# Rotary attention with a mixture of experts: who casts q and k, into how many buffers, and in which step each projection runs

## The chip, the cores and the metric

The kernel runs on one core of one Trainium2 chip. The metric is the time of one execution on the device in microseconds, the median of several. Engines go by the profile's names: PE is the matrix engine and PEld its weight load, DVE the vector engine, ACT the scalar engine, POOL GpSimd, and SP the engine that only issues DMAs here.

## The reference

The input is x of 8 batches, 512 tokens and 128 channels. One layer of attention with 16 heads of 64 and a causal mask comes first, then a mixture of 8 experts.

```python
x = x + attn(_layernorm(x))          # q, k, v = x@Wq+bq, x@Wkv+bkv; rope on q and k; 16 heads of 64
#   scores = q k^T / sqrt(64), causal; softmax; probs v; @Wo + bo
x = x + ffn(_layernorm(x))           # shared geglu + the geglu of the one expert with the largest logit
```

Everything is float32 in and out. The kernel reaches the precision by splitting operands into a high and a low part and adding up three products.

## The kernel before, in words

The attention comes first. A **group** is four heads; there are 4 groups in a batch and so 32 in the run, numbered g. A group is worked off in 12 **steps** t = 0 to 11: for each of its four heads three units of query rows (rows 0 and 1, row 2, row 3 of the four 128-row blocks, with the key blocks that the mask leaves). Every engine has an order of work written out by hand, and semaphores tie the engines together.

In a step PE turns the probabilities of the next step (L918), multiplies the scores of three steps ahead (L906, with the mask added by L909), does one extra piece of work, a **chunk**, and multiplies probabilities by values (L932). DVE takes the row maxima of the scores (L653) and the low part of the turned probabilities (L659). ACT does the exponentials (L484) and the high part (L492). POOL has no work in a step; it works once per group.

The chunks of a group go through two banks of PSUM in turn (ps_m), and a chunk waits until the bank has been read by the chunk two before. SLOT_OF (L49) says in which step each chunk runs. QB is the second half of q for group g+1, and V01 and V23 are the values of g+1. QA, KA and KB are the first half of q and both halves of k for group g+2. OT0 and OT1 turn the output of g, WO multiplies it by the output weights (half of it in the step before its slot), and BACK turns the sum back in the second group of a batch (hg = 1). LNT turns the next batch's normalised x, LN2 the normalised x for the experts, and LG is the router's product.

A group's q and k take this way. ACT adds the bias to QA, KA and KB (L463, L469), and DVE does QB's product at step 0 (L612). POOL multiplies by cosine and sine (L370, L377) and adds (rotate, L385). ACT casts the rotated k and q to the high part (`high`, L456), k at step 2 and q at step 4, in its own order of work. POOL subtracts for the low parts (k_low L390, q_low L395). SP then issues 16 DMAs, four for each head (L281, L285), that bring the parts from `halves` into `stack`, from which PE takes the scores. The scores of the next group begin at step 9, as they are three steps ahead. There is one buffer `halves`: ACT waits before its cast until all DMAs of the group before have landed (L455). In hg = 1 POOL also normalises twice: norm_rows for the next batch, between k_low and q_low, and norm2_rows for the experts, after q_low.

After the attention comes the mixture (the function of that name), which the change does not touch.

Of the kernel before, what the change touches and what calls it, by code (L numbers as in the profile page):

```python
# [48 lines left out]
SLOT_OF = {QB: 0, OT0: 1, OT1: 2, LG: 3, BACK: 3, V01: 4, V23: 5, LNT: 6, WO: 7, QA: 8, KA: 9, KB: 10, LN2: 11}  # L49
# [39 lines left out]
def attention(nc, ctx, x, wqk, wv, wo, bqk, bv, bo, tables, x_res, xn2, logits, xt2_all, zeros_to, consts):  # L89
# [8 lines left out]
    w_raw = sb("aw_raw", [P, NG * (4 * P + GW)], F32)  # L98
# [33 lines left out]
    xt_hi = sb("xt_hi", [P, SEQ], F16)  # L132
    xt_lo = sb("xt_lo", [P, SEQ], F16)
# [37 lines left out]
    with ExitStack() as pctx:  # L171
# [80 lines left out]
        def _(sp):  # L252
# [16 lines left out]
            def stack_head(G, h):  # L269
# [8 lines left out]
                for ab in range(2):  # L278
                    src = halves[HALF * h:HALF * (h + 1), ab, :, :].bitcast(F32)
# [41 lines left out]
        def _(pool):  # L321
# [65 lines left out]

            def k_low(G):
                pool.wait_ge(rhi, 2 * G + 1)
                nc.gpsimd.tensor_tensor(halves[:, :, 3, :], rot[:, 0, :, :], halves[:, :, 0, :].bitcast(F32),  # L390
                                        ALU.subtract).then_inc(rlo, 1)

            def q_low(G):
                pool.wait_ge(rhi, 2 * G + 2)
                nc.gpsimd.tensor_tensor(halves[:, :, 2, :], rot[:, 1, :, :], halves[:, :, 1, :].bitcast(F32),  # L395
                                        ALU.subtract).then_inc(rlo, 1)
# [25 lines left out]
            rotate(1, 0)  # L422
            for b in range(BATCH):
                batch(b, b == BATCH - 1)
# [3 lines left out]
        def _(act):  # L428
# [3 lines left out]
            nc.scalar.activation(squares[:, 0:NG * (4 * P + GW)], w_raw[:, :], ACT.Square, accum_out=w_sum[:, 0:1]).then_inc(wsum, 1)  # L432
# [6 lines left out]
            def xt_high(b, at):  # L439
                m, bank = at  # L440
                act.wait_ge(chunk, m + 1)
                nc.scalar.copy(xt_hi[:, :], ps_m[:, bank, :]).then_inc(xt_h, 1)
# [7 lines left out]
            def high(G, kq, first):  # L450

                act.wait_ge(radd, 2 * G + kq + 1)
                if not first:
                    for h in range(GROUP):
                        act.wait_ge(stacked[h], 64 * G)  # L455
                nc.scalar.copy(halves[:, :, kq, :], rot[:, kq, :, :]).then_inc(rhi, 1)  # L456
# [44 lines left out]
            def batch(b, last):  # L501
                for hg in range(NG):
                    tail = last and hg == NG - 1
                    G = NG * b + hg + 1
                    for t in range(STEPS):
# [8 lines left out]
                        if not tail:  # L514
                            for c in range(2):
                                if t == SLOT_OF[(V01, V23)[c]]:
                                    v_first(G, c, (hg + 1) % 2, chunk_at(b, hg, (V01, V23)[c]), False)
                            if t == 2:
                                high(G, 0, False)
                            if t == 4:  # L520
                                high(G, 1, False)
                        if t == SLOT_OF[QA] and not (last and hg >= NG - 2):
                            q_bias(G + 1, (hg + 2) % NG, chunk_at(b, hg, QA))
                        for kind in (KA, KB):
                            if t == SLOT_OF[kind] and not (last and hg >= NG - 2):
                                k_bias(G + 1, kind, (hg + 2) % NG, chunk_at(b, hg, kind), False)
                        if hg == 1 and t == SLOT_OF[LN2]:
                            xt2_copy(b, chunk_at(b, hg, LN2))
                        if hg == 2 and not last and t == SLOT_OF[LNT]:
                            xt_high(b + 1, chunk_at(b, hg, LNT))  # L530
# [17 lines left out]
            high(0, 0, True)  # L548
            for ab in range(2):
                k_bias(1, ab, 1, first_chunk(8 + ab), False)  # L550
            high(0, 1, True)
# [14 lines left out]
        def _(dve):  # L566
# [35 lines left out]
            def xt_low(b, bank):  # L602
                dve.wait_ge(xt_h, b + 1)
                nc.vector.tensor_tensor(xt_lo[:, :], ps_m[:, bank, :], xt_hi[:, :], ALU.subtract).then_inc(xt_l, 1)
# [97 lines left out]
            def batch(b, last):  # L702
                for hg in range(NG):
                    tail = last and hg == NG - 1
                    g = NG * b + hg
                    for t in range(STEPS):
# [10 lines left out]
                        if t == SLOT_OF[QB] and not tail:  # L717
                            q_products(g + 1, 1, (hg + 1) % NG, chunk_at(b, hg, QB), False)
# [952 lines left out]
```

## Time and profile before

| | |
|---|---|
| median of 3 runs | 1139.05 us (1132.92 to 1139.93) |
| the profiled execution | 1135.83 us, of which its span 1134.0 us |
| busy share of the span | PE 84%, PEld 65%, DVE 73%, ACT 67%, POOL 64% |
| mean granted clock of PE | 0.940 |
| DMAs from halves to stack | 512 of 192 KB, 3.9 us from issue to landing |

A busy share is an average over the attention and the mixture. PE's ends are modelled, so a busy PE is not PE at its peak. Times in the views are counted from the span's start.

### The profile page before, as it was taken

The page shows a single profiled execution, that of the slowest core. Times are in us where ns is not written, and L with a number is a line of the kernel's source. Part 1 is how long each engine was busy: PE and PEld are TensorE (multiplying, and loading weights), DVE is VectorE, ACT ScalarE, POOL GpSimd, SP SyncE. Part 2 cuts the span into 40 slices and gives each one's busy share as a digit, 9 for nine tenths or more (in the row PEclk, how much of TensorE's full clock was granted, in tenths as well). Part 3 has the DMA queues.
Part 4 walks back from the last instruction along what each step waited for, and adds up shares of the span by engine and source line. Part 5 has one row for each costly group of instructions (what it writes and reads, how often), then busy time and mean ns, then how long its engine had stood idle before and what let it go on. Part 6 is the DMA issues. An engine that isn't in the chain of part 4 may idle for free. (4 is left out here: it accounts for less than half of the span.)

```text
span 1134.0 us, 25932 instructions
## 1 busy us (share of the span) xinstructions
PE 949.8 (84%) x9149; PEld 734.8 (65%) x9149; DVE 826.1 (73%) x1735; ACT 762.5 (67%) x1932; POOL 722.9 (64%) x451
## 2 busy tenths in 40 slices
PE   3578998888898989889898989898986588879995
PEld 1456766666676766667666767666664466558884
DVE  5767888778787867776786878787876677636663
ACT  4467887778688868777786888787874356524442
POOL 3458667667776676585677767756740286746664
PEclk9689999999899989998998999999998599879998
DMA  6785555666565555556665655566660344212220
GB/s 231 154 161 131 114 112 121 149 140 142 126 142 118 113 131 116 126 125 139 130 145 116 149 115 114 131 129 139 142 152 19 139 148 123 79 44 61 70 62 13
DMA packets 71694, 136.38 MB, mean 120 GB/s; under 512 B 13168, under 2 KB 32502, under 8 KB 71312
## 3 DMA queue, kind: packets, MB, share of 16 engines
q1 hardware_dynamic: 68048, 128.39, 50.3%
q0 software_dynamic: 3520, 6.32, 1.9%
q8 instruction: 77, 1.26, 0.5%
q14 instruction: 49, 0.40, 0.1%
HBM read 20.85 MB, written 11.70 MB: 29 GB/s over the span
## 5 line engine op out<-in xcount | busy, mean ns | idle before, releaser
L653 DVE TENSOR_REDUCE negmax<-ps_s 128x1 f32<-128x128 f32 (+3 forms) x512 | 236.9, 483 | 146.6 <-PE ps_s L909 144.8
L906 PE MATMUL ps_s<-stack 128*128 128x128 f32 (+3 forms) x1024 | 265.8, 362 | 67.8 <-DMA stack<-halves 56.8
L484 ACT ACTIVATE probs<-ps_s,negmax 128x128 f32<-128x128 f32 (+3 forms) x512 | 270.0, 533 | 63.8 <-DVE negmax L653 62.5
L659 DVE TENSOR_TENSOR pt_lo<-ps_pt,pt_hi 128x384 f16<-128x384 f32 (+1 forms) x384 | 228.6, 595 | 42.0 <-ACT pt_hi L492 42.0
L918 PE MATMUL ps_pt<-ident,probs 128*128 128x128 f32 x1280 | 222.5, 289 | 25.2 <-ACT probs L484 24.0
L492 ACT CAST pt_hi<-ps_pt 128x384 f16<-128x384 f32 (+1 forms) x384 | 198.9, 518 | 2.3 <-PE ps_pt L918 1.9
L906 PEld LDWEIGHTS ps_s<-stack 128*128 128x128 f32 x1024 | 149.9, 198 | 76.7 <-DMA stack<-halves 65.5
L370 POOL TENSOR_TENSOR prod<-k_half,rope 128x1024 f32<-128x1024 f32 x64 | 151.6, 2387 | 70.7 <-ACT k_half L463 70.6
L932 PEld LDWEIGHTS ps_o<-v_parts,pt_hi 128*128 128x128 f16 x2560 | 147.8, 99 | 75.0 <-DVE pt_lo L659 26.4
L932 PE MATMUL ps_o<-v_parts,pt_hi 128*128 128x64 f16 x2560 | 166.5, 194 | 13.4 <-DVE pt_lo L659 13.1
L385 POOL TENSOR_TENSOR rot<-prod 128x1024 f32<-128x1024 f32 x62 | 147.0, 2387 | 20.9 <-DVE prod L612 16.1
L918 PEld LDWEIGHTS ps_pt<-ident,probs 128*128 128x128 f32 x1280 | 137.4, 144 | 33.1 <-ACT probs L484 30.6
L932 PE MATMUL ps_o<-v_parts,pt_lo 128*128 128x64 f16 x1280 | 154.5, 194 | 0.0
L377 POOL TENSOR_TENSOR prod<-qa_half,rope 128x1024 f32<-128x1024 f32 x30 | 70.6, 2352 | 102.1 <-ACT qa_half L469 102.1
L932 PEld LDWEIGHTS ps_o<-v_parts,pt_lo 128*128 128x128 f16 x1280 | 117.3, 99 | 0.0
L484 ACT ACTIVATION_READ_ACCUMULATOR probs<-ps_s,negmax 128x1 f32 x512 | 105.6, 206 | 0.0
L463 ACT ACTIVATE k_half<-ps_m,bqk_s 128x512 f32<-128x512 f32 x64 | 44.6, 697 | 87.2 <-PE ps_m L816 87.2
L395 POOL TENSOR_TENSOR halves<-rot,halves 128x1024 fp32r<-128x1024 f32 x31 | 73.3, 2365 | 40.9 <-ACT halves L456 40.9
L909 PE MATMUL ps_s<-causal,ident_b 128*128 128x128 bf16 x512 | 97.7, 232 | 0.0
L390 POOL TENSOR_TENSOR halves<-rot,halves 128x1024 fp32r<-128x1024 f32 x31 | 73.3, 2364 | 23.7 <-ACT halves L456 23.7
L909 PEld LDWEIGHTS ps_s<-causal,ident_b 128*128 128x128 bf16 x512 | 40.4, 100 | 62.6 <-issue 56.6
L456 ACT CAST halves<-rot 128x1024 fp32r<-128x1024 f32 x64 | 66.9, 1045 | 12.3 <-DMA stack<-halves 11.1
(185 smaller groups left out, 1992.6 us busy)
## 6 DMA issues: line engine op xcount, KB each, us to landing
stack<-halves SPq DMA_DIRECT2D x512, 192.0 KB, 3.9
w_raw<-w_experts_dram SPq DMA_DIRECT2D x8, 768.0 KB, 4.9
routed<-zero_row SPq DMA_DIRECT2D x1, 2515.5 KB, 20.0
rows<-routed SPq DMA_DIRECT2D x39, 64.5 KB
xn<-xn_t SPq DMA_DIRECT2D x9, 256.0 KB, 4.3
xt_all<-xt SPq DMA_DIRECT2D x9, 256.0 KB, 4.0
rope<-rope_dram SPq DMA_DIRECT2D x1, 2048.0 KB, 9.6
xt_raw<-xt_all SPq DMA_DIRECT2D x8, 256.0 KB, 4.5
```

The costliest lines, as they stand in the source:

```text
L370: nc.gpsimd.tensor_tensor(prod[:, 0, ab, :, :], k_half[:, ab:ab + 1, :].broadcast_to([P, 2, SEQ]), rope[:, 0, ab, :, :], ALU.mult).then_in ...
L385: nc.gpsimd.tensor_tensor(rot[:, kq, :, :], prod[:, kq, 0, :, :], prod[:, kq, 1, :, :], ALU.add).then_inc(radd, 1)
L390: nc.gpsimd.tensor_tensor(halves[:, :, 3, :], rot[:, 0, :, :], halves[:, :, 0, :].bitcast(F32), ALU.subtract).then_inc(rlo, 1)
L395: nc.gpsimd.tensor_tensor(halves[:, :, 2, :], rot[:, 1, :, :], halves[:, :, 1, :].bitcast(F32), ALU.subtract).then_inc(rlo, 1)
L484: last = nc.scalar.activation(probs[u][:, cols], ps_s[:, j % 2, cols], ACT.Exp, bias=negmax[:, par, i, h:h + 1], accum_out=rowsum[:, par, ...
L492: nc.scalar.copy(pt_hi[u][:, :, :].rearrange("p k q -> p (k q)"), ps_pt[:, j % 2, 0:len(UNITS[u]) * P]).then_inc(pthi, 1)
L653: last = nc.vector.tensor_reduce(negmax[:, par, i, h:h + 1], ps_s[:, j % 2, cols], AX_X, ALU.max, negate=True)
L659: nc.vector.tensor_tensor(pt_lo[u][:, :, :].rearrange("p k q -> p (k q)"), ps_pt[:, j % 2, 0:len(UNITS[u]) * P], pt_hi[u][:, :, :].rearran ...
L906: nc.tensor.matmul(ps_s[:, j % 2, cols], st[:, part, q0:q0 + P], st[:, 0, 0:w], start=(cols.start == 0 and part == 1), stop=False, skip_gr ...
L909: last = nc.tensor.matmul(ps_s[:, j % 2, cols][:, i * P:(i + 1) * P], ident_b[:, :], causal[:, :], start=False, stop=True, skip_group_chec ...
L918: last = nc.tensor.transpose(ps_pt[:, j % 2, k * P:(k + 1) * P], probs[u][:, k * P:(k + 1) * P], ident[:, :])
L932: last = nc.tensor.matmul(out, pt[:, blk, :], v_parts[:, par, v, k, h * DHEAD:(h + 1) * DHEAD], start=(k == 0 and pt is pt_hi[u] and v == ...
```

## The change

- `halves` becomes two buffers, one for even and one for odd groups. The raw weights `w_raw`, used only at the start, lie in the second of them.
- POOL casts the high parts of q and k (from group 1 on); ACT casts only those of group 0. POOL's wait for landed DMAs is for the group two before.
- POOL's order for group G = g+1 is now: rotate q, high q, q_low, (norm_rows in hg = 0), first product of q for G+1, (norm2_rows in hg = 1), products of k for G+1, rotate k, high k, k_low for G+1. So k of G+1 is finished before q of G+1 is begun.
- QA, KA and KB move from steps 8, 9, 10 to 4, 5, 6; V01 and V23 from 4, 5 to 9, 10; WO from 7 to 8; LNT from step 6 of hg = 2 to step 7 of hg = 1; LG from step 3 to step 11. xt_hi and xt_lo get two buffers, one per batch in turn.

```diff
-SLOT_OF = {QB: 0, OT0: 1, OT1: 2, LG: 3, BACK: 3, V01: 4, V23: 5, LNT: 6, WO: 7, QA: 8, KA: 9, KB: 10, LN2: 11}
+SLOT_OF = {QB: 0, OT0: 1, OT1: 2, BACK: 3, LNT: 7, QA: 4, KA: 5, KB: 6, WO: 8, V01: 9, V23: 10, LN2: 11, LG: 11}
...
-    kinds += {1: [BACK, LN2], 2: [LG] if last else [LG, LNT]}.get(hg, [])
+    kinds += {1: [BACK, LN2] if last else [BACK, LN2, LNT], 2: [LG]}.get(hg, [])
...
-    w_raw = sb("aw_raw", [P, NG * (4 * P + GW)], F32)
...
-    xt_hi = sb("xt_hi", [P, SEQ], F16)
-    xt_lo = sb("xt_lo", [P, SEQ], F16)
+    xt_hi = sb("xt_hi", [P, 2, SEQ], F16)
+    xt_lo = sb("xt_lo", [P, 2, SEQ], F16)
...
-    halves = sb("halves", [P, 2, 4, SEQ], F32R)
+    halves = [sb(f"halves{i}", [P, 2, 4, SEQ], F32R) for i in range(2)]
...
+    w_raw = halves[1][:, :, :, :].rearrange("p a k s -> p (a k s)").bitcast(F32)[:, 0:NG * (4 * P + GW)]
...
+            def high(G, kq):
+
+                pool.wait_ge(radd, 2 * G + kq + 1)
+                if G == 1:
+                    pool.wait_ge(wsplit, len(w_pieces))
+                if G > 1:
+                    for h in range(GROUP):
+                        pool.wait_ge(stacked[h], 64 * (G - 1))
+                nc.gpsimd.tensor_copy(halves[G % 2][:, :, kq, :], rot[:, kq, :, :]).then_inc(rhi, 1)
...
                 rotate(G, 1)
-                k_low(G)
+                high(G, 1)
+                q_low(G)
                 if norm is not None:
                     norm_rows(norm)
-                q_low(G)
+                if next_k:
+                    q_first(G + 1)
                 if norm2 is not None:
                     norm2_rows(norm2)
                 if next_k:
-                    q_first(G + 1)
                     k_products(G + 1)
                     rotate(G + 1, 0)
+                    high(G + 1, 0)
+                    k_low(G + 1)
...
-                        group_work(NG * b + hg + 1, b + 1 if hg == 1 and not last else None,
+                        group_work(NG * b + hg + 1, b + 1 if hg == 0 and not last else None,
...
             k_products(1)
             rotate(1, 0)
+            high(1, 0)
+            k_low(1)
...
-            def high(G, kq, first):
+            def high(G, kq):
 
                 act.wait_ge(radd, 2 * G + kq + 1)
-                if not first:
-                    for h in range(GROUP):
-                        act.wait_ge(stacked[h], 64 * G)
...
-                            if t == 2:
-                                high(G, 0, False)
-                            if t == 4:
-                                high(G, 1, False)
...
-                        if hg == 2 and not last and t == SLOT_OF[LNT]:
-                            xt_high(b + 1, chunk_at(b, hg, LNT))
+                        if hg == 1 and not last and t == SLOT_OF[LNT]:
+                            xt_high(b + 1, chunk_at(b, hg, LNT, last))
```

## Rows read from the trace of the kernel before

**Rows 1.** Windows: the attention; us, each engine's busy us (instructions), clock, DMA.
```profile
53.00:864.00 811.00, 715.96 (x7919) 548.66 (x7918) 623.58 (x1333) 626.39 (x1685) 550.36 (x273) 0.97 0.60 130
```

**Rows 2.** Waits, 53 to 864 us: who for whom, total us, times, longest.
```profile
PE ps_s L906 <- DMA stack<-halves: 56.8, 32, 5.7
PE ps_pt L918 <- ACT probs L484: 24.0, 24, 2.3
PE ps_o L932 <- DVE pt_lo L659: 12.5, 48, 0.5
...
POOL halves L395 <- ACT halves L456: 40.9, 24, 2.5
POOL halves L390 <- ACT halves L456: 23.7, 31, 2.0
...
ACT halves L456 <- DMA stack<-halves: 11.1, 19, 1.7
```

**Rows 3.** Waits of SP's queue in the same stretch.
```profile
SPq L281 <- POOL halves L395: 349.8, 31, 15.7
SPq L281 <- PE ps_s L909: 12.7, 32, 1.0
```

**Rows 4.** Timeline of one hand-over: POOL, SP, PE; start, us, [idle before, releaser].
```profile
418.01 2.37 POOL L385 TENSOR_TENSOR rot<-prod 128x1024 f32<-128x1024 f32 x1 [0.32 <-issue]
420.93 2.37 POOL L390 TENSOR_TENSOR halves<-rot,halves 128x1024 fp32r<-128x1024 f32 x1 [0.55 <-ACT halves L456]
424.96 2.37 POOL L395 TENSOR_TENSOR halves<-rot,halves 128x1024 fp32r<-128x1024 f32 x1 [1.67 <-ACT halves L456]
...
427.36 0.54 SPq L281 DMA_DIRECT2D stack<-halves  x1
...
433.45 0.72 PE L906 MATMUL ps_s<-stack 128*128 128x128 f32 x4 [1.20 <-DMA stack<-halves]
```

**Rows 5.** Timeline of the same hand-over in a group with hg = 1.
```profile
494.10 2.37 POOL L385 TENSOR_TENSOR rot<-prod 128x1024 f32<-128x1024 f32 x1
...
502.84 2.37 POOL L395 TENSOR_TENSOR halves<-rot,halves 128x1024 fp32r<-128x1024 f32 x1
...
510.79 1.23 PE L906 MATMUL ps_s<-stack 128*128 128x128 f32 x4 [3.27 <-DMA stack<-halves]
```

**Rows 6.** Windows: one plain group, and the stretch after that last wait.
```profile
440.00:464.10 24.10, 21.55 (x251) 16.43 (x248) 19.03 (x38) 19.61 (x54) 16.46 (x8) 1.00 0.58 126
...
510.80:517.50 6.70, 6.70 (x39) 4.65 (x40) 2.82 (x7) 2.46 (x7) 2.83 (x2) 0.52 0.98 214
```

**Rows 7.** Timeline: ACT's cast of k at step 2, and PE behind it.
```profile
444.48 1.05 ACT L456 CAST halves<-rot 128x1024 fp32r<-128x1024 f32 x1
445.44 0.68 ACT L484 ACTIVATE probs<-ps_s,negmax 128x512 f32<-128x512 f32 x1
...
446.26 0.65 PE L918 MATMUL ps_pt<-ident,probs 128*128 128x128 f32 x4 [0.63 <-ACT probs L484]
```

**Rows 8.** Groups of POOL's instructions by form; xcount | busy us, mean ns.
```profile
L1196 POOL TENSOR_TENSOR we<-w_raw,we 128x256 fp32r<-128x256 f32 x48 | 39.8, 863 | 14.7 <-ACT we L1258 14.6
...
L325 POOL MEMSET o_sb<- 128x1024 f32 x1 | 0.9, 947 | 0.0
```

**Rows 9.** Groups of DVE and ACT instructions in the attention, 53 to 864 us.
```profile
L456 ACT CAST halves<-rot 128x1024 fp32r<-128x1024 f32 x62 | 64.8, 1045 | 11.2 <-DMA stack<-halves 11.1
...
L681 DVE TENSOR_TENSOR ot_lo<-ps_m,ot_hi 128x512 f16<-128x512 f32 x64 | 43.5, 680 | 0.0
L646 DVE SCALAR_TENSOR_TENSOR v_parts<-ps_m,v_parts 128x512 f16<-128x512 f32 x62 | 42.7, 688 | 2.0 <-ACT v_parts L476 0.8
L670 DVE TENSOR_TENSOR o_sb<-ps_o,recip 128x512 f32<-128x512 f32 x62 | 42.5, 686 | 1.1
L612 DVE SCALAR_TENSOR_TENSOR prod<-ps_m,bqk_s,rope 128x1024 f32<-128x1024 f32 x30 | 38.2, 1274 | 0.0
```

**Rows 10.** Timeline of the start: POOL, DVE and the first scores.
```profile
32.91 3.20 POOL L385 TENSOR_TENSOR rot<-prod 128x1024 f32<-128x1024 f32 x1
...
33.84 3.35 DVE L641 SCALAR_TENSOR_TENSOR wqk_lo<-aw_raw,up,wqk_hi 128x1024 f16<-128x1024 f32 x1
...
40.72 1.28 DVE L787 SCALAR_TENSOR_TENSOR wo_lo<-xn,up,wo_hi 128x1024 f16<-128x1024 f32 x1 [0.73 <-ACT wo_hi L555]
...
42.24 1.19 PE L906 MATMUL ps_s<-stack 128*128 128x128 f32 x4 [10.12 <-DVE wo_lo L787]
```

More of the change, by code:

```diff
@@ L278, in stack_head @@
                 for ab in range(2):
[L279 removed]
+                    src = halves[G % 2][HALF * h:HALF * (h + 1), ab, :, :].bitcast(F32)
                     dst = stack[h][HALF * ab:HALF * (ab + 1), :, :].bitcast(F32)
@@ L394, in q_low @@
                 pool.wait_ge(rhi, 2 * G + 2)
-                nc.gpsimd.tensor_tensor(halves[:, :, 2, :], rot[:, 1, :, :], halves[:, :, 1, :].bitcast(F32),
+                nc.gpsimd.tensor_tensor(halves[G % 2][:, :, 2, :], rot[:, 1, :, :], halves[G % 2][:, :, 1, :].bitcast(F32),
                                         ALU.subtract).then_inc(rlo, 1)
@@ L431, in _ @@
             squares = rot[:, :, :, :].rearrange("p k h s -> p (k h s)").bitcast(BF16)
-            nc.scalar.activation(squares[:, 0:NG * (4 * P + GW)], w_raw[:, :], ACT.Square, accum_out=w_sum[:, 0:1]).then_inc(wsum, 1)
+            nc.scalar.activation(squares[:, 0:NG * (4 * P + GW)], w_raw, ACT.Square, accum_out=w_sum[:, 0:1]).then_inc(wsum, 1)
             def w_high(k):
@@ L441, in xt_high @@
                 act.wait_ge(chunk, m + 1)
-                nc.scalar.copy(xt_hi[:, :], ps_m[:, bank, :]).then_inc(xt_h, 1)
+                nc.scalar.copy(xt_hi[:, b % 2, :], ps_m[:, bank, :]).then_inc(xt_h, 1)
             def xt2_copy(b, at):
@@ L603, in xt_low @@
                 dve.wait_ge(xt_h, b + 1)
-                nc.vector.tensor_tensor(xt_lo[:, :], ps_m[:, bank, :], xt_hi[:, :], ALU.subtract).then_inc(xt_l, 1)
+                nc.vector.tensor_tensor(xt_lo[:, b % 2, :], ps_m[:, bank, :], xt_hi[:, b % 2, :], ALU.subtract).then_inc(xt_l, 1)
             def q_products(G, ab, hg, at, first):
@@ L717, in batch @@
                         if t == SLOT_OF[QB] and not tail:
-                            q_products(g + 1, 1, (hg + 1) % NG, chunk_at(b, hg, QB), False)
+                            q_products(g + 1, 1, (hg + 1) % NG, chunk_at(b, hg, QB, last), False)
                         if not tail:
@@ L721, in batch @@
                                 if t == SLOT_OF[(V01, V23)[c]]:
-                                    v_low(g + 1, c, (hg + 1) % 2, chunk_at(b, hg, (V01, V23)[c])[1])
+                                    v_low(g + 1, c, (hg + 1) % 2, chunk_at(b, hg, (V01, V23)[c], last)[1])
                         for c in range(2):
@@ L729, in batch @@
                         if hg == 1 and t == SLOT_OF[BACK]:
-                            residual(b, chunk_at(b, hg, BACK))
+                            residual(b, chunk_at(b, hg, BACK, last))
                         if t == STEPS - 2:
@@ L741, in batch @@
                             ln_stats(b + 2, b + 1, stats, mv, ln)
-                        if hg == 2 and not last and t == SLOT_OF[LNT]:
-                            xt_low(b + 1, chunk_at(b, hg, LNT)[1])
+                        if hg == 1 and not last and t == SLOT_OF[LNT]:
+                            xt_low(b + 1, chunk_at(b, hg, LNT, last)[1])
             dve.wait_ge(in_x0, 16)
@@ L773, in _ @@
                 dve.wait_ge(rhi, kq + 1)
-                nc.vector.tensor_tensor(halves[:, :, 2 if kq else 3, :], rot[:, kq, :, :], halves[:, :, kq, :].bitcast(F32),
+                nc.vector.tensor_tensor(halves[0][:, :, 2 if kq else 3, :], rot[:, kq, :, :], halves[0][:, :, kq, :].bitcast(F32),
                                         ALU.subtract).then_inc(rlo, 1)
@@ L847, in bank_read, with project_qk, project_v, project @@
                     pe.wait_ge(lgd, b + 1)
-            def project_qk(kind, hg, bank):
-                split3(ps_m[:, bank, :], wqk_hi[:, hg, kind, :], wqk_lo[:, hg, kind, :], xt_hi[:, :], xt_lo[:, :]).then_inc(chunk, 1)
-            def project_v(c, hg, bank):
+            def project_qk(kind, hg, bank, x):
+                split3(ps_m[:, bank, :], wqk_hi[:, hg, kind, :], wqk_lo[:, hg, kind, :], xt_hi[:, x, :], xt_lo[:, x, :]).then_inc(chunk, 1)
+            def project_v(c, hg, bank, x):
                 for u in range(2):
                     t = 2 * c + u
-                    last = split3(ps_m[:, bank, u * GW:(u + 1) * GW], xt_hi[:, t * P:(t + 1) * P], xt_lo[:, t * P:(t + 1) * P],
+                    last = split3(ps_m[:, bank, u * GW:(u + 1) * GW], xt_hi[:, x, t * P:(t + 1) * P], xt_lo[:, x, t * P:(t + 1) * P],
                                   wv_hi[:, hg, :], wv_lo[:, hg, :])
                 last.then_inc(chunk, 1)
-            def project(kind, hg, bank):
+            def project(kind, G, bank):
+                hg, x = G % NG, G // NG % 2
                 if kind <= QB:
-                    project_qk(kind, hg, bank)
+                    project_qk(kind, hg, bank, x)
                 else:
-                    project_v(0 if kind == V01 else 1, hg, bank)
+                    project_v(0 if kind == V01 else 1, hg, bank, x)
             def turn_x(b, xn, ln, bank):
@@ L940, in issue @@
                         pe.wait_ge(xt_l, b + 2)
-                    project(kind, (hg + 2) % NG, bank)
+                    project(kind, g + 2, bank)
                 elif kind in (QB, V01, V23):
-                    project(kind, (hg + 1) % NG, bank)
+                    project(kind, g + 1, bank)
                 elif kind in (OT0, OT1):
```

16 lines of the change are left out of this document (8 added, 8 removed).

## The prediction

> **What bounds the kernel now.** I read the windows first, for the stretch in which the change works. The attention takes 811 of the span's 1134 us, and in it PE is busy for 716 us, ACT for 626, DVE for 624 and POOL for 550 [rows 1]. PE is the bound and stands still for 95 us. Then the waits, to see what ends those 95 us: 56.8 are waits of the scores for the DMA into stack, once per group; 24.0 are waits of the turned probabilities for ACT's exponentials; 12.5 are waits of the values for DVE [rows 2]. That leaves under 2 us, so these three are the whole loss that shows as idle time.
>
> The timelines say why the scores wait. POOL rotates q at 418.01, subtracts for k at 420.93 and for q at 424.96, each time after a wait for ACT's cast; q_low ends at 427.33, SP issues at 427.36, and the scores start 6.1 us after that, PE having stood for 1.20 us [rows 4]. SP's queue agrees: it waits 349.8 us for q_low, and only 12.7 for PE to free a stack [rows 3]. So the chain from q to the scores is too long, not the DMA queue too full. With hg = 1, norm_rows stands before q_low: rotation to q_low's end takes 11.1 us instead of 9.3, and PE stands for 3.27 us [rows 5]. Right after that wait PE works for 6.7 us at a granted clock of 0.52, the lower level of 1.2 GHz, although it is busy all the time [rows 6].
>
> The 24 us at ACT: its cast of k takes 1.05 us at step 2 and the next exponential starts only behind it, for which PE waits 0.63 us [rows 7].
>
> **The change, part by part.**
>
> *The cast moves to POOL.* ACT loses 62 casts of 1045 ns, 64.8 us, and the 11.1 us that it waited for DMAs before them [rows 9, 2]. POOL gains 62 copies of 128x1024 whose price no row shows. The nearest are a memset of that size, which writes one stream in 947 ns [rows 8], and the subtraction, which reads two and writes one in 2.37 us [rows 4]. The copy reads one and writes one, so I take the middle, 1.66 us, and keep 0.95 and 2.37 as ends. One row points higher: a 128x256 tensor_tensor takes 863 ns [rows 8], which at four times the columns is 3.45 us. The Trainium skill, GPSIMD Engine Reference, section 4.1, has one-input operations at roughly line rate; at its 1.2 GHz that is, as an estimate, 0.85 us and a little more, and the sum below would then be some 5 us lower.
>
> *The chain from q to the scores.* From q's rotation on there are now rotation, copy and subtraction, all on POOL: 2.37 + 1.66 + 2.37 and two hand-overs of about 0.2 us make 6.8 us (6.1 to 7.5), where rows 4 show 9.3. That is 2.5 us earlier (1.8 to 3.2) against a mean wait of 56.8 / 32 = 1.8 us: plain groups are covered. With hg = 1 it is 4.3 us earlier against 3.27. But the normalisation, some 3.5 us, now lies in hg = 0 behind q_low, and POOL passes part of it on: it has nine instructions in a group, 7 x 2.37 + 2 x 1.66 and nine gaps of 0.1, 20.8 us, while a plain group without its waits is 21.55 us of PE [rows 6]. So hg = 0 runs over by up to 2.8 us, and hg = 1 begins its rotation late by so much. I leave 6 us of the wait standing (8 groups of 0.75): a gain of 50.8 us, with 30 and 56.8 as ends. The wait for buffers costs nothing: the group two before has landed a whole group earlier. SP issues the same DMAs in the same order. Those of head 3 may now wait at SP for its last scores at step 8, a wait that costs 0.4 us a time today [rows 3], but head 3 is used nine steps after head 0.
>
> *The clock.* At a mean of 0.97 the attention loses at most 0.03 x 811 = 24 us to the lower level [rows 1]; the one stretch I looked at comes straight behind the long wait and costs 6.7 x 0.48 = 3.2 us [rows 6]. Eight groups have hg = 1, and the first group waits longest (5.7 us). I take half, 12 us; ends 0 and 24.
>
> *ACT without casts.* The 24.0 us fall in steps where ACT has the cast of k. In hg = 0 DVE has statistics at step 3, in hg = 1 the residual, so another wait may come out there. I take 14 us; ends 7 and 24.
>
> *The chunks that move.* Each is the same PE work in another step; the bank that a chunk waits for is read within two steps on either plan. QA, KA and KB come to ACT at steps 4 to 6, in the place of two casts and two value copies. The router moves to step 11, its copy on DVE with it; LNT comes to hg = 1, where norm_rows has been done a group before. These I cost at nothing; PE's own queue hides them, and where DVE is late they add to the next term. The value chunks at 9 and 10 matter: v_low, 688 ns, lands on DVE just before the two normalisations (686), QB's product (1274) and the two ot_low (680), which run without idle time before them today [rows 9]. DVE's extra work from step 9 to 2 becomes 2 x 0.69 + 2 x 0.69 + 1.27 + 2 x 0.68 = 5.4 us in six steps, with one step to PE's lead of three to absorb it. I take 0.13 us a group, 4 us; ends 0 and half of all v_low, 21 us.
>
> *The start.* The new copy and k_low for group 1 run once the weights are split, beside DVE's wo_lo, which the first scores wait for [rows 10]. POOL and DVE slowed each other there: 3.20 us for a rotation, 3.35 for a split with two inputs from SBUF, against 2.37 and 1.28. I put 1.5 us on the path; ends 0 and 2.4. The Trainium skill, SBUF — State Buffer, section Who interferes with whom, says that such a pair shuts each other out for a whole instruction; by that the term is 2.4. It also says that a DVE instruction with one SBUF input does not contend, and the steady subtractions at 2.37 us agree.
>
> **The sum.** 50.8 + 12 + 14 - 4 - 1.5 = 71.3 us less. From the profiled execution, 1135.83, that is 1064.5; this execution lies 3.2 under the median of 1139.05, and with half of that I say 1066.
>
> **The rivals.**
>
> 1. *DVE takes the gain back.* The crowding from step 9 to 2 costs its upper end (17 us more) and ACT's relief comes to nothing (14 more): 1097. For it: DVE is busy for 77% of the attention. Against it: its work does not grow.
> 2. *POOL becomes the bound* at a copy like its subtraction. A group is then 9 x 2.37 + 0.9 = 22.2 us, with 3.5 more in two groups of four 24.0, against 811 - 71 over 32, 23.1: 0.9 x 31 = 28 us more, 1094. For it: POOL's plan has no slack in hg = 0 and 1. Against it: a copy reads one stream less. The Trainium skill, Perfetto Trace Analysis, section Optimizing GPSIMD Operations, advises other engines where possible, since POOL is generally slower; by that rule this rival would be the likeliest case, and the trace agrees in so far as ACT casts 1024 columns in 1.05 us where POOL's subtraction takes 2.37.
> 3. *Slower: the copy is slower than the subtraction.* POOL's total is 550 + 62 copies + 28 of gaps, and the last group has no POOL work, 20 us; it fills today's 811 us at 3.4 us a copy. Above that each tenth costs 6 us. At 3.45 and 0.4 us of wait for each hand-over to and from the copy it is 1163. For it: the 863 ns row. Against it: that operation has two inputs and a short shape.
> 4. *The wait stays.* Something else, such as landing DMAs, sets step 9, and ACT's gain goes into the crowding: 1136. Against it: SP waits for POOL alone.
>
> **How the numbers follow.** The forecast has 0.60, with a range of its own of 1046 to 1085; rivals 1 to 4 have 0.14, 0.13, 0.07 and 0.06. The range goes from 1046 to 1106 and so takes in rivals 1 and 2. About 1% is what a measurement of this kernel can tell. Faster by more: 0.60 + 0.14 + 0.13 = 0.87; within it 0.06; slower 0.07.
>
> **What would show it.** The copies on POOL at 0.95 to 2.4 us; the waits of the scores for stack at 56.8 down to about 6; q_low ending some 6.8 us after the start of q's rotation; the mean clock of the attention above 0.98; ACT's busy time 65 us down; DVE without idle time from step 9 to 2. The forecast is wrong if POOL's idle time in the attention falls to nothing, or if waits of the values for DVE grow well past 12.5 us.

## The result, and the profile after

The changed kernel takes 1033.97 us (median of 4, 1032.52 to 1038.05); the kernel before, run beside it, 1135.99 (4 runs, 1131.62 to 1139.93). The ratio is 0.911, with an interval of 0.906 to 0.916. That is faster, as forecast, but 32 us faster than the 1066 forecast, and below the range's low end of 1046.

The profiled execution took 1032.52 us, its span 1030.7 against 1134.0. The first fence is the page of after: busy time, and the granted clock in 40 slices.

```profile
PE 916.6 (89%) x9149; PEld 718.6 (70%) x9149; DVE 825.4 (80%) x1735; ACT 698.6 (68%) x1870; POOL 784.9 (76%) x513
...
PEclk9589999999999999999999999999995998799998
```

The next two are the attention of after: the windows view, as in rows 1, whole and its first 23 us alone, and the waits, as in rows 2.

```profile
53.00:763.00 710.00, 684.10 (x7938) 533.72 (x7935) 623.38 (x1334) 563.79 (x1624) 610.32 (x333) 1.00 0.68 148
...
53.00:76.00 23.00, 18.93 (x193) 14.56 (x191) 14.37 (x36) 13.83 (x39) 21.64 (x13) 0.85 1.13 218
```

```profile
PE ps_o L942 <- DVE pt_lo L667: 21.0, 70, 0.4
...
PE ps_s L916 <- DMA stack<-halves: 4.4, 2, 4.1
```

The attention takes 710 us instead of 811 [rows 1]; 101 of the 103 us of span come from there. They split into two: PE's idle time falls from 95 to 26 us, by 69 us, and its busy time from 716 to 684, by 32, with the same matmuls. Of the idle time, the wait for stack goes from 56.8 to 4.4 (4.1 of it in the first group), the 24.0 at ACT's exponentials are gone, and the wait for DVE rises from 12.5 to 21.0 [rows 2]: together 67.9. The busy time goes with the clock. Before, a mean of 0.97 loses 24 us; after, only the first wait for stack has a fall behind it, and the 0.85 of the first 23 us loses 3.4. So the clock gives back some 20.5 us. For the other 11 nothing shows a cause; PE's ends are modelled.

SP's waits in the same stretch, as in rows 3, and the hand-over with hg = 1, as in rows 5. SP still waits mostly for POOL; its wait for PE to free a stack has doubled to 25.9 us, and yet after the first group the scores no longer wait for a stack.

```profile
SPq L281 <- POOL halves L405: 242.0, 31, 10.9
SPq L281 <- PE ps_s L919: 25.9, 33, 1.2
```

```profile
707.02 2.36 POOL L385 TENSOR_TENSOR rot<-prod 128x1024 f32<-128x1024 f32 x1 [3.24 <-issue]
709.45 1.04 POOL L396 CAST halves<-rot 128x1024 fp32r<-128x1024 f32 x1
710.56 2.38 POOL L405 TENSOR_TENSOR halves<-rot,halves 128x1024 fp32r<-128x1024 f32 x1
...
712.97 0.55 SPq L281 DMA_DIRECT2D stack<-halves  x1
...
719.57 0.70 PE L916 MATMUL ps_s<-stack 128*128 128x128 f32 x4
```

From the rotation's start to q_low's end it is now 5.92 us, where the prediction said 6.8 and the same kind of group took 11.1 before [rows 5]; the scores at 719.57 wait for nothing. Behind this stands the row that the trace of before could not show, the price of the copy (groups by form; xcount | busy us, mean ns | idle before):

```profile
L396 POOL CAST halves<-rot 128x1024 fp32r<-128x1024 f32 x62 | 64.3, 1037 | 6.1 <-DVE wv_lo L649 2.1
```

It is 1.04 us, where 1.66 was assumed. DVE's reciprocal runs once in each of the 32 groups, so its first and last start give the mean length of a group. In after (line, count, ns, first to last start):

```profile
L672 DVE RECIPROCAL recip<-rowsum x32: 240/243/244, 77.3 to 763.6; 128x16 f32<-128x16 f32 x32
```

(763.6 - 77.3) / 31 = 22.14 us; before, with 77.5 to 864.7, 25.39. The last column of this table is worked out in the same way from each run's own profile. Ratios are to the kernel before on the same chip.

| run | median us (lowest to highest) | ratio [interval] | mean group us |
|---|---|---|---|
| after | 1033.97 (1032.52 to 1038.05) | 0.911 [0.906, 0.916] | 22.14 |
| e12_copy_1p6 | 1054.36 (1050.50 to 1059.13) | 0.930 [0.927, 0.933] | 22.66 |
| e3_copy_two_inputs | 1073.82 (1064.94 to 1078.88) | 0.944 [0.940, 0.949] | 23.15 |
| e1_casts_on_act | 1080.00 (1079.77 to 1082.43) | 0.950 [0.946, 0.954] | 23.45 |
| e2_pool_casts_alone | 1153.57 (1150.34 to 1155.01) | 1.015 [1.010, 1.019] | 25.75 |
| e6_old_steps | 1149.00 (1142.95 to 1152.93) | 1.014 [1.009, 1.018] | 25.85 |
| e7_one_buffer | 1163.95 (1162.24 to 1171.80) | 1.030 [1.025, 1.035] | 26.26 |
| e4_late_by_2 | 1047.87 (1046.11 to 1049.60) | 0.926 [0.923, 0.930] | 22.51 |
| e5_late_by_4 | 1068.81 (1062.34 to 1069.94) | 0.943 [0.939, 0.947] | 23.24 |
| e11_norm_after_q | 1116.55 (1107.88 to 1117.30) | 0.984 [0.976, 0.992] | 24.69 |
| e8_qb_ahead | 1055.97 (1054.20 to 1060.07) | 0.928 [0.924, 0.932] | 22.78 |
| e9_qb_ahead_lnt0 | 1026.19 (1021.96 to 1028.34) | 0.907 [0.901, 0.914] | 21.76 |
| e10_spread | 1025.26 (1023.44 to 1028.36) | 0.906 [0.900, 0.913] | 21.88 |

### The profile page after: what moved, and what is told of

The parts are those of the page before. It is cut to its first block and busy times, and to the rows that moved or that the text cites. A ratio compares the mean times of both kernels' runs of the same rounds, so it can differ in the third digit from the quotient of the medians.

```text
span 1030.7 us, 25930 instructions
## 1 busy us (share of the span) xinstructions
PE 916.6 (89%) x9149; PEld 718.6 (70%) x9149; DVE 825.4 (80%) x1735; ACT 698.6 (68%) x1870; POOL 784.9 (76%) x513
## 5 line engine op out<-in xcount | busy, mean ns | idle before, releaser
L916 PE MATMUL ps_s<-stack 128*128 128x128 f32 (+3 forms) x1024 | 259.8, 356 | 15.2 <-DVE wo_lo L795 9.9
L928 PE MATMUL ps_pt<-ident,probs 128*128 128x128 f32 x1280 | 217.9, 285 | 0.1
L942 PEld LDWEIGHTS ps_o<-v_parts,pt_hi 128*128 128x128 f16 x2560 | 145.1, 98 | 86.5 <-DVE pt_lo L667 31.9
L916 PEld LDWEIGHTS ps_s<-stack 128*128 128x128 f32 x1024 | 146.5, 194 | 16.4 <-issue 10.0
L928 PEld LDWEIGHTS ps_pt<-ident,probs 128*128 128x128 f32 x1280 | 135.1, 142 | 1.0 <-ACT probs L496 0.3
L396 POOL CAST halves<-rot 128x1024 fp32r<-128x1024 f32 x62 | 64.3, 1037 | 6.1 <-DVE wv_lo L649 2.1
L1221 POOL DMA_INDIRECT out_dram<-res,rows x39 | 39.7, 1018 | 32.3 <-DVE res L1453 32.3
```

Of the source, the lines that this page charges most:

```text
L916: nc.tensor.matmul(ps_s[:, j % 2, cols], st[:, part, q0:q0 + P], st[:, 0, 0:w], start=(cols.start == 0 and part == 1), stop=False, skip_gr ...
L928: last = nc.tensor.transpose(ps_pt[:, j % 2, k * P:(k + 1) * P], probs[u][:, k * P:(k + 1) * P], ident[:, :])
L942: last = nc.tensor.matmul(out, pt[:, blk, :], v_parts[:, par, v, k, h * DHEAD:(h + 1) * DHEAD], start=(k == 0 and pt is pt_hi[u] and v == ...
```

## The experiments

My theory after the result was the prediction's: the change shortens a chain that is too long, and each part of it buys a part of that. The rival: one part carries nearly all of it. The expectations name theories by letters and give each its number. Edits are to the kernel after unless the text says "before".

### What the copy's price is worth

**e12_copy_1p6** puts a memset of 128x512 ahead of each copy, so that POOL pays about what the prediction assumed.

```diff
+                nc.gpsimd.memset(late[:, kq, :], 0.0)
                 nc.gpsimd.tensor_copy(halves[G % 2][:, :, kq, :], rot[:, kq, :, :]).then_inc(rhi, 1)
```

> The changed kernel with a memset of 512 columns (0.52 us, its result not used) ahead of each of POOL's copies, so that a copy costs about the 1.6 us that the prediction took (1.66) instead of 1.04. Theory K: the plan of POOL then overruns hg = 0 by 1.6 us and passes it on, so hg = 1 starts late, waits about 1 us for stack, too short for the clock to fall: 2 to 2.5 us a batch, 1044 to 1058 us, and about half of the 32 us by which the forecast missed is the price of the copy. Rival L, that the price made no difference as far as 1.6 us, and the miss lies in the terms taken at half: 1033 to 1040 us.

Measured 1054.36. The groups view has both, and the waits (53 to 750 us) what they bring:

```profile
L398 POOL CAST halves<-rot 128x1024 fp32r<-128x1024 f32 x62 | 64.3, 1037 | 0.0
...
L397 POOL MEMSET late<- 128x512 f32 x62 | 32.6, 525 | 5.7 <-DVE wv_lo L651 2.1
```

```profile
PE ps_s L918 <- DMA stack<-halves: 12.3, 11, 2.5
```

1.04 + 0.53 and a gap make about 1.64 us. At this price the kernel takes 1054 us, as the first theory has it, so about 20 of the 32 us of the miss are the price of the copy and 12 are other terms. The wait for stack is 8 us longer than in after, and PE still does not wait for the exponentials; for the rest of the 20 the profile shows no cause.

**e3_copy_two_inputs** makes the copy a subtraction of zero.

```diff
-                nc.gpsimd.tensor_copy(halves[G % 2][:, :, kq, :], rot[:, kq, :, :])
+                nc.gpsimd.tensor_tensor(halves[G % 2][:, :, kq, :], rot[:, kq, :, :],
+                    zero_row[:, 0:1].unsqueeze(1).broadcast_to([P, 2, SEQ]), ALU.subtract)
```

> The changed kernel with POOL's copy (1.04 us) made as a subtraction of zero, which reads two inputs as the subtractions of 2.37 us do. It is the price at the upper end of my range. Theory A: POOL's nine instructions then take 22.2 us, 25.7 with a normalisation, on average 24.0 against the 22.3 us of a group now, so POOL bounds the attention and the waits for stack come back: 1075 to 1100 us. Rival D, that POOL's price hardly matters, since it still has 97 us idle in the attention: 1034 to 1045 us.

Measured 1073.82, just under the first theory's range. The first fence is its group, the second its waits (53 to 750 us), the third its windows in two neighbouring groups:

```profile
L396 POOL TENSOR_TENSOR halves<-rot,zero_row 128x1024 fp32r<-128x1024 f32 x62 | 117.4, 1893 | 6.9 <-DVE wv_lo L649 2.2
```

```profile
PE ps_s L916 <- DMA stack<-halves: 25.1, 16, 3.4
```

```profile
191.60:215.90 24.30, 21.84 (x253) 16.78 (x251) 19.06 (x39) 18.17 (x53) 23.75 (x12) 1.00 0.68 152
215.90:238.10 22.20, 21.80 (x264) 17.22 (x264) 19.13 (x39) 17.64 (x52) 20.33 (x10) 1.00 0.67 145
```

With the broadcast operand it took 1.89 us, not the 2.37 that its expectation goes by. The mean group says more: from 1.04 to 1.64 us of copy it grows by 0.52 us, 0.9 per us of price; from 1.64 to 1.89 by 0.49, 1.9 per us. The growth lies in two of every four groups. In the second batch those with hg = 1 and 2 take 22.6 and 22.1 us in after, 22.9 and 23.5 in e12, 24.1 and 24.3 in e3, while the other two stay at 22.2 to 22.3 in all three. In the longer of the two windows POOL is busy for 23.75 of 24.30 us, in the other it has time left: POOL has become the bound in half of the groups. 2.37 would give, as an estimate along the steeper slope, 24.1 us a group, 0.9 x 31 = 28 us over e3's profile of 1064.94 (the fastest of its five runs): 1093. That is near rival 2's 1094, but no run has that price.

### Undoing one part each

**e1_casts_on_act** gives ACT its two casts back; buffers, steps and POOL's order stay.

```diff
                 rotate(G, 1)
-                high(G, 1)
                 q_low(G)
...
                     rotate(G + 1, 0)
-                    high(G + 1, 0)
                     k_low(G + 1)
... in ACT's steps
+                        if t == 2 and not tail:
+                            high(G, 1)
+                        if t == 11 and not (last and hg >= NG - 2):
+                            high(G + 1, 0)
```

> The changed kernel (1034 us) with one part undone: ACT makes the casts again, q at step 2 and k of the group after at step 11; the steps, the two buffers and the order of k stay as changed. Theory A, that the cast on ACT is what delayed the exponentials and that the chain to the scores has only about 1 us to spare: the waits of PE for the exponentials come back with about 0.7 us a group and the waits for stack with a few tenths, no stretch at the lower clock, 1055 to 1075 us. Rival B, that the new steps and k's lead made the gain whoever casts: 1032 to 1042 us.

Measured 1080.00, 46 us over after and outside both forecasts. Its waits, 53 to 750 us:

```profile
PE ps_pt L934 <- ACT probs L496: 40.0, 43, 1.1
```

PE's wait for the exponentials is back, at 40.0 us and more than before, and the clock of the attention stays at 1.00. So the casts on ACT, at these two steps, cost PE directly; the prediction took 14 us for this. Read the other way round: steps, buffers and order alone, with the casts left on ACT, are worth 5.0%, and moving the casts on top of them another 3.9 points.

**e2_pool_casts_alone** goes the other way: the kernel before with POOL's casts, and nothing else changed.

```diff
                 rotate(G, 1)
+                high(G, 0)
                 k_low(G)
+                high(G, 1)
... in ACT's steps
-                            if t == 2:
-                                high(G, 0, False)
-                            if t == 4:
-                                high(G, 1, False)
```

> The kernel before with one part of the change alone: POOL makes the casts, with the one buffer, the old steps and the old order of k and q. Theory A: rotation, two copies and two subtractions on POOL take 9.2 us, as long as the chain with ACT's waits took (9.3), and with hg = 1 the normalisation comes on top, so the waits for stack and the stretches at the lower clock stay or grow; only the waits for ACT (24 us) go: 1110 to 1135 us. Rival C, that the cast's engine is the whole gain: 1035 to 1060 us.

Measured 1153.57: 1.5% slower than before, where both theories had it faster. Its waits, 53 to 750 us:

```profile
PE ps_s L911 <- DMA stack<-halves: 80.5, 26, 6.1
```

ACT's wait is gone, yet the wait for stack grows past the 56.8 of before. Freeing ACT is worth nothing while something else sets the group.

**e6_old_steps** puts the old steps into after and keeps the casts, both buffers and POOL's order.

```diff
-SLOT_OF = {QB: 0, OT0: 1, OT1: 2, BACK: 3, LNT: 7, QA: 4, KA: 5, KB: 6, WO: 8, V01: 9, V23: 10, LN2: 11, LG: 11}
+SLOT_OF = {QB: 0, OT0: 1, OT1: 2, LG: 3, BACK: 3, V01: 4, V23: 5, LNT: 6, WO: 7, QA: 8, KA: 9, KB: 10, LN2: 11}
```

> The changed kernel with the table of steps of the kernel before (QA, KA, KB at 8 to 10, V at 4 and 5, WO at 7, LG at 3, the turn of the next x at 6 but still with hg = 1). Theory A: k's products come four steps later on POOL, and k's cast and subtraction now stand before q's rotation, so q_low ends about where it did in the kernel before and the waits for stack come back with 1 to 1.5 us a group; with hg = 1 the normalisation is no longer in that chain, so no long wait and no fall of the clock; ACT stays relieved: 1065 to 1085 us. Rival I, that the steps don't matter: 1032 to 1042 us.

Measured 1149.00, 115 us over after; both theories were wrong, and this run broke the first: POOL needs only 5.9 us from q's rotation (264.06) to q_low's end (269.98), as in after, and yet the wait for stack is longer than before. Its waits (53 to 750 us), and the timeline of one group (start, us, [idle before, releaser]):

```profile
PE ps_s L916 <- DMA stack<-halves: 66.7, 27, 3.9
```

```profile
251.08 0.72 PE L916 MATMUL ps_s<-stack 128*128 128x128 f32 x4 [2.30 <-DMA stack<-halves]
...
253.38 4.71 POOL L370 TENSOR_TENSOR prod<-k_half,rope 128x1024 f32<-128x1024 f32 x2 [2.18 <-ACT k_half L475]
...
254.45 0.72 ACT L475 ACTIVATE k_half<-ps_m,bqk_s 128x512 f32<-128x512 f32 x1
...
258.17 2.39 POOL L385 TENSOR_TENSOR rot<-prod 128x1024 f32<-128x1024 f32 x1
260.62 1.04 POOL L396 CAST halves<-rot 128x1024 fp32r<-128x1024 f32 x1
261.74 2.37 POOL L400 TENSOR_TENSOR halves<-rot,halves 128x1024 fp32r<-128x1024 f32 x1
264.06 2.38 POOL L385 TENSOR_TENSOR rot<-prod 128x1024 f32<-128x1024 f32 x1
266.50 1.04 POOL L396 CAST halves<-rot 128x1024 fp32r<-128x1024 f32 x1
267.62 2.36 POOL L405 TENSOR_TENSOR halves<-rot,halves 128x1024 fp32r<-128x1024 f32 x1
...
270.00 0.55 SPq L281 DMA_DIRECT2D stack<-halves  x1
...
275.60 0.61 PE L916 MATMUL ps_s<-stack 128*128 128x128 f32 x3 [2.36 <-DMA stack<-halves]
```

This is a closed loop. The scores stand at step 9, and KA and KB at 9 and 10 stand behind them in PE's order. So k's bias on ACT comes after the scores, POOL starts k 2.3 us after them, works 16.6 us without a pause up to q_low, and 5.6 us later the next scores can start: 24.5 us, from 251.08 to 275.60. PE waits whatever its own work is. Some 15 us more of PE's waits come from other places, both once in each of seven batches: 7.9 for DVE's low part of the values and 6.9 for POOL's normalised x for the experts. The kernel before turns the same loop with ACT's casts in it (ACT, POOL and PE of before):

```profile
434.99 0.69 ACT L463 ACTIVATE k_half<-ps_m,bqk_s 128x512 f32<-128x512 f32 x1 [1.68 <-PE ps_m L816]
435.75 4.72 POOL L370 TENSOR_TENSOR prod<-k_half,rope 128x1024 f32<-128x1024 f32 x2 [1.05 <-ACT k_half L463]
440.55 4.71 POOL L385 TENSOR_TENSOR rot<-prod 128x1024 f32<-128x1024 f32 x2
445.61 2.37 POOL L390 TENSOR_TENSOR halves<-rot,halves 128x1024 fp32r<-128x1024 f32 x1 [0.34 <-ACT halves L456]
449.64 2.37 POOL L395 TENSOR_TENSOR halves<-rot,halves 128x1024 fp32r<-128x1024 f32 x1 [1.67 <-ACT halves L456]
...
457.60 0.73 PE L906 MATMUL ps_s<-stack 128*128 128x128 f32 x4 [1.31 <-DMA stack<-halves]
```

From the scores at 433.45 [rows 4] to these it is 24.15 us. In e2 POOL's casts have taken the place of the waits for ACT, and from the scores at 440.37 to the next at 464.62 it is 24.25 us: the same length, which is why e2 gains nothing. With QA, KA and KB at 4 to 6, as in after, k's projection is issued ahead of the scores that wait, and the loop is open.

**e7_one_buffer** keeps all but the second buffer.

```diff
-    halves = [sb(f"halves{i}", [P, 2, 4, SEQ], F32R) for i in range(2)]
+    halves = [sb("halves", [P, 2, 4, SEQ], F32R)] * 2
...
-                if G > 1:
-                    for h in range(GROUP):
-                        pool.wait_ge(stacked[h], 64 * (G - 1))
+                for h in range(GROUP):
+                    pool.wait_ge(stacked[h], 64 * G)
```

> The changed kernel with one buffer for the parts instead of two (the raw weights in a tile of their own again): POOL's cast waits until all DMAs of the group before have landed. Theory A: head 3 of that group is scored last at step 8 and its DMAs land some 6 us later, about when POOL reaches k's cast, so the second buffer is worth little: 1034 to 1045 us. Rival J, that the second buffer carries the gain: above 1060 us, with POOL waiting for landing DMAs in every group.

Measured 1163.95, the slowest of all, as the second theory has it. Its waits (53 to 860 us), and the timeline of POOL and SP:

```profile
POOL halves L395 <- DMA stack<-halves: 180.3, 30, 8.2
...
PE ps_s L915 <- DMA stack<-halves: 84.6, 29, 4.7
```

```profile
265.97 1.04 POOL L395 CAST halves<-rot 128x1024 fp32r<-128x1024 f32 x1 [7.72 <-DMA stack<-halves]
...
272.96 2.37 POOL L404 TENSOR_TENSOR halves<-rot,halves 128x1024 fp32r<-128x1024 f32 x1
...
275.36 0.55 SPq L281 DMA_DIRECT2D stack<-halves  x1
...
288.10 0.98 SPq L285 DMA_DIRECT2D stack<-halves  x1
...
292.35 1.04 POOL L395 CAST halves<-rot 128x1024 fp32r<-128x1024 f32 x1 [3.88 <-DMA stack<-halves]
```

Another closed loop, of 26.4 us (265.97 to 292.35): k's cast to q_low's end 9.4; SP's 16 issues from 275.36 to 289.08, 13.7; the last landing 3.3; then k's cast of the next group. Without the second buffer k cannot be finished ahead. The prediction left SP's issue time out of its list. What one buffer costs with the new steps and POOL's old order, where k's cast stands later, was not run.

### The clock

**e4_late_by_2** and **e5_late_by_4** keep POOL busy 2.0 and 3.9 us longer ahead of q's cast, with hg = 1 alone.

```diff
+                if norm2 is not None:
+                    for i in range(2):   # e5: range(4)
+                        nc.gpsimd.tensor_tensor(late[:, i, :], ones_f[:, 0:4], mhalf[:, :], ALU.pow)
                 high(G, 1)
```

> The changed kernel with POOL kept busy with two short instructions (about 2.2 us in all, results not used) ahead of q's cast in the groups with hg = 1. The stack parts land 1.0 us before the scores need them there, so PE waits about 1.2 us in eight groups. Theory G, that the lower clock follows only the long waits of PE (in the kernel before each of ten falls came behind a wait of 1.95 us or more, and none behind waits of 1.0 to 1.5): no fall, 8 x 1.2 = 10 us, 1040 to 1048 us. Rival H, that the clock fell for another reason: the same time, so this run is the lower leg of the next one.

> The same with four such instructions, about 4.4 us: PE waits about 3.4 us in the eight groups with hg = 1. Theory G: a stretch at the lower clock behind most of these waits, each 3.4 to 6.8 us long and costing half of that, so 8 x 3.4 = 27 us of waits and 13 to 27 us of clock: 1070 to 1090 us, mean granted clock of the attention 0.96 to 0.98. Rival H, that the clock has nothing to do with these waits: 1058 to 1064 us and a mean of 1.00.

Measured 1047.87, as expected, and 1068.81, between its two forecasts and 1.2 us under the first theory's range. The windows from 76 to 750 us, e4 first, e5 second:

```profile
76.00:750.00 674.00, 647.25 (x7462) 501.19 (x7460) 589.09 (x1258) 532.96 (x1533) 604.00 (x337) 1.00 0.66 145
```

```profile
76.00:750.00 674.00, 634.62 (x7231) 492.05 (x7230) 571.96 (x1223) 517.40 (x1486) 601.16 (x342) 0.98 0.63 139
```

In that stretch of e4 PE waits at most 0.8 us for stack, less than the 1.2 expected, and the clock holds; only about half of the 14 us over after shows as idle time of PE, and the rest has no cause in the profile. In e5 it waits 2.1 to 3.5 us in every group with hg = 1, and the clock falls to its lower level behind five of these eight waits. The windows of the 6.7 us behind two such waits, the first of 2.52 us and the second of 2.50:

```profile
659.80:666.50 6.70, 6.70 (x77) 5.56 (x77) 5.49 (x12) 4.39 (x12) 6.62 (x4) 1.00 0.96 213
470.90:477.60 6.70, 6.69 (x45) 5.55 (x46) 2.93 (x6) 2.45 (x7) 6.62 (x4) 0.52 0.98 219
```

PE is busy throughout in both, with 77 matmuls at 2.4 GHz in the one and 45 in the other, at the lower level of 1.2 GHz. The group with the first wait takes 25.4 us from reciprocal to reciprocal, the one with the second 28.1. So a wait of this length is sometimes paid for twice, as idle time and as slow work behind it. The long wait of before ended like the second [rows 5, 6].

**e11_norm_after_q** takes the kernel before and moves one thing, norm_rows to behind q_low.

```diff
-                if norm is not None:
-                    norm_rows(norm)
                 q_low(G)
+                if norm is not None:
+                    norm_rows(norm)
```

> The kernel before with one line moved: norm_rows stands behind q_low instead of ahead of it, still with hg = 1. POOL has 4 to 5 us idle there, so nothing else comes later. Theory G: the wait for stack with hg = 1 goes from 3.3 to about 1.3 us and the falls of the clock that came behind eight of them go too: 8 x 2.0 = 16 us of waits and 12 to 24 us of clock, 1094 to 1110 us. Rival H, that the clock falls for another reason: 1116 to 1124 us, with as many falls as before.

Measured 1116.55. The time lies in the second theory's range, but the second theory had as many falls of the clock as before, and they are gone. Its windows, and its waits from 53 to 750 us:

```profile
76.00:750.00 674.00, 601.75 (x6809) 462.84 (x6805) 536.34 (x1147) 539.56 (x1449) 490.99 (x246) 1.00 0.61 133
```

```profile
PE ps_s L906 <- DMA stack<-halves: 37.3, 29, 3.6
```

The clock comes back to 1.00, as the first theory has it, but the wait for stack is still there 29 times, and the mean group is 24.69 us, at the loop's 24 to 25. Doing away with the long waits is worth 1.6% (0.8 to 2.4); the other 7 points need the rest of the change, the open loop and the relief of ACT.

### One step further

**e8_qb_ahead** projects the second half of q one group ahead too, at step 7; **e9_qb_ahead_lnt0** also moves the turn of the next x to step 0; **e10_spread** spreads the chunks over the steps.

```diff
... e8
-SLOT_OF = {QB: 0, OT0: 1, ...
+SLOT_OF = {QB: 7, OT0: 1, ...
...
-                            q_products(g + 1, 1, (hg + 1) % NG, chunk_at(b, hg, QB, last), False)
+                            q_products(g + 2, 1, (hg + 2) % NG, chunk_at(b, hg, QB, last), False)
... e9: LNT: 7 becomes LNT: 0
... e10
+SLOT_OF = {LNT: 0, OT0: 1, OT1: 2, BACK: 3, QA: 3, V01: 4, KA: 5, V23: 6, KB: 7, QB: 8, WO: 10, LN2: 11, LG: 11}
```

> The changed kernel with QB, too, one group ahead and at step 7, so that DVE's product for it (1.27 us) leaves step 0 and lies where DVE has idle time. Theory E, that DVE bounds steps 11 to 3 now (22 us of waits of the values for DVE, and more that hides under PE's modelled ends): 1000 to 1020 us and those waits below 8 us. Rival F, that PE's own work is the bound and DVE's lateness is taken up: 1028 to 1036 us.

> The kernel with QB one group ahead at step 7, with the turn of the next x moved from step 7 to step 0 (hg = 1). In the run before it the other three groups of a batch became 0.35 to 0.45 us shorter, as theory E has it, while hg = 1 grew from 23.0 to 27.2 us, since at step 7 PE waited up to 2.3 us for the low part of x and fell to the lower clock behind it. Theory E: without that meeting at step 7, hg = 1 takes 22.2 to 22.8 us and the kernel 1012 to 1024 us, with no fall of the clock in the attention. Rival F, that hg = 1 finds another wait: above 1028 us.

> The same, with the chunks that load DVE spread between those that don't: QA 3, V01 4, KA 5, V23 6, KB 7, QB 8, WO 10. Theory E: DVE is late nowhere but at the statistics, so the groups come to PE's own work, about 21 us and 22.5 with hg = 1: 1004 to 1018 us and waits of the values for DVE under 8 us. Rival F: later KA and KB push k's chain on POOL past the scores, waits for stack come back: above 1025 us.

e8 took 1055.97, slower than after, and missed both forecasts; its waits, 53 to 750 us, say why:

```profile
PE ps_m L823 <- DVE xt_lo L612: 16.3, 7, 2.3
```

QB at step 7 now stands beside the turn of the next x, and PE waits 2.33 us for DVE's low part once in each of seven batches, each time with a fall of the clock behind it (0.98 from 76 to 750 us). e9 takes the turn away from there and reaches 1026.19, between its two forecasts of 1012 to 1024 and over 1028; its groups with hg = 1 take 22.3 us and no fall follows, as theory E has it. e10 reaches 1025.26: it misses theory E's 1004 to 1018 and lies at the edge of rival F's range, though the waits for stack that rival F names do not come back (3.4 us, nearly all in the first group). Beside the kernel before on the same chip both gain 4 to 5 us over after (0.907 and 0.906 against 0.911), and their mean groups are 0.38 and 0.26 us shorter, but the intervals of the ratios overlap with that of after, so the gain over after is likely and not settled.

## Why the prediction was right about the sign, and wrong about the size

- **What bounds the kernel.** Right in place: the three waits were the whole idle time, and 67.9 of the 69.1 us of idle time that went are theirs. Wrong in kind: "the chain from q to the scores is too long" is the step that failed in the mechanism. e6 has that chain at 5.9 us, shorter than the 6.8 that was to cover the plain groups, and waits longer than before. What has to be short is the loop from one group's scores over k's products and q_low to the next scores, 24.15 us in before and 24.5 in e6; e2 leaves it as long and loses 1.5%. What opens it are the steps 4 to 6 and the second buffer, which the prediction costed at nothing (115 us in e6, 130 in e7). So that the whole change still came out faster, as forecast, is in part luck: these two parts were in it.
- **The copy's price, 1.66 us taken, 1.04 measured.** This is the first term that was mis-sized, and it is worth about 20 us (e12). The middle of two ends was taken though the copy, like the memset of 947 ns [rows 8], has no second input to read. What a price costs was too small as well: by the prediction's own sum the lower price takes off no more than the 6 us of wait that it left standing. The Trainium skill, GPSIMD Engine Reference, section 4.1, has one-input operations at roughly line rate; the trace agrees, at 1.037 us against the estimate of 0.85 and a little more.
- **Stack, -50.8 taken, -52.4 measured.** Right in size; only the first group's wait is left.
- **The clock, -12 taken, -20.5 by the granted clock**, and 32 by PE's busy time. "I take half" failed: every fall in the attention before began in or right behind one of the waits for stack or for ACT, and the change removes both but for the first group's wait.
- **ACT, -14 taken, -24.0 measured.** "Another wait may come out there" did not happen at ACT. ACT's busy time fell by 62.6 us (626.4 to 563.8), near the 65 forecast.
- **DVE, +4 taken, +8.5 measured**, 21.0 us in 70 short waits, within its ends of 0 and 21, though beyond the 12.5 us that the prediction named as a sign of being wrong.
- **The start, +1.5 taken, 0.7 measured.** POOL's k_low for group 1 runs beside DVE's wo_lo, which takes 2.08 us instead of 1.28, and the first scores start at 42.92 instead of 42.24 [rows 10]. By the end of the first group this has been made up: the first reciprocal starts at 77.3, before at 77.5.

```profile
39.29 2.34 POOL L400 TENSOR_TENSOR halves<-rot,halves 128x1024 fp32r<-128x1024 f32 x1
...
40.63 2.08 DVE L795 SCALAR_TENSOR_TENSOR wo_lo<-xn,up,wo_hi 128x1024 f16<-128x1024 f32 x1 [0.72 <-ACT wo_hi L563]
...
42.92 1.20 PE L916 MATMUL ps_s<-stack 128*128 128x128 f32 x4 [9.95 <-DVE wo_lo L795]
```

- **The sum and the range.** The measured terms make 52.4 + 20.5 + 24 - 8.5 = 88.4 us of the 103 of span; 11 more are in PE's busy time, 1 in its other idle time, and 2 lie after the attention. The favourable ends of the prediction's own terms (56.8, 24, 24, 0, 0) add up to 104.8 us, to 1031 from the 1135.83 profiled. The result lies close to that, but not by these terms alone: 11 us of it have no cause that the profile shows. The low end of 1046 treated the ends as if they would not come together. The clock and ACT's wait came at their ends at e12's price too, so these two halves were wrong whatever the copy took: a term goes as a whole when its cause goes.
- **The rivals.** DVE's extra wait came out, at a fraction of rival 1. Rival 2 did not come true at 1.04 us, and e3 shows it beginning at 1.89. The Trainium skill, Perfetto Trace Analysis, section Optimizing GPSIMD Operations, prefers other engines; here the runs decide against it, as the same casts cost 46 us more on ACT (e1), which was short of time, than on POOL, which at 1.04 us a copy just had it. Rival 3's price of over 3.4 us and rival 4's unchanged wait were not seen in after; but e6 and e2 are rival 4 for half of the change: the wait stayed, and grew.

## What to carry to other kernels

When PE waits once a round for the end of a chain, follow the chain back past its first instruction: if it starts behind the very instruction that waits, it is a loop, and its length is the round, whatever is shaved off elsewhere. Such a loop is opened by issuing its start ahead of the wait and by a buffer for the round after; with the casts on POOL and its new order neither was worth anything here without the other (e6, e7), nor was the freed engine without both (e2). And where a loss has one cause, such as the long waits behind which the clock falls, it goes with the cause or stays with it: the forecast has two cases there and not a mean.

## What the runs showed of the hardware

- POOL's price depends on what it reads, for 128x1024 into fp32r: 1.04 us for a cast of one input, 1.89 with a second input broadcast from one column, 2.37 with two full ones. The one memset of that size, into f32, took 0.95, so the read of one stream adds about 0.09 us.
- In these traces the granted clock fell in the attention only in or right behind a long wait of PE: in before, ten times, in or right behind waits of 1.95 to 5.74 us, and in e8 behind seven of seven of 2.33 us; but one wait of 2.25 us in before had none, nor had three of the eight in e5, of 2.10 to 2.61 us, nor one of 3.23 us in e6. Such a wait can cost more than itself: in e5 the groups with a wait of 2.50 to 2.57 us take 25.4 us without a fall, 26.8 to 27.0 with a fall in three cases, and 28.1 with the longer fall shown above, so 1.4 to 2.8 us for a fall.
- SP needs 0.55 to 1.5 us to issue one of these DMAs, 13.7 us for the 16 of a group (e7). It shows only when somebody waits for the last of them.
